# Writing a product straight to bf16, and one exponential call for eight, in an RWKV block with a mixture of experts

**Profile.** One profiled execution on the slowest core, in us unless ns is written; L12 is line 12 of the kernel. 1 busy time (PEld: TensorE's weight loads), 2 busy tenths in 40 slices (PEclk: granted clock), 3 DMA queues, 4 the chain that ended last, 5 costly groups with the idle time before them and its releaser, 6 DMA issues.

```text
span 3086.9 us, 22364 instructions; the slowest of 8 cores (3078.8 to 3086.9 us)
## 1 busy us (share of the span) xinstructions
PE 1858.9 (60%) x7648; PEld 779.9 (25%) x7648; DVE 1387.4 (45%) x2028; ACT 352.7 (11%) x663; POOL 67.9 (2%) x88
## 2 busy tenths in 40 slices
PE   3404404403503168877877878778778778778775
PEld 1101101101201033333333333333333333333332
DVE  4454454455445652235435434434434434434443
ACT  0320230230130000010010010010010000000000
POOL 0000000000001000000000000000000000000000
PEclk8657757756756678988988898889899898889888
DMA  6402401401305300002212212212213203203102
GB/s 140 79 0 55 82 0 27 78 4 27 55 0 70 53 16 7 1 12 37 35 22 40 35 17 46 34 15 47 35 15 48 35 14 48 35 14 48 28 1 109
DMA packets 69200, 112.83 MB, mean 37 GB/s; under 512 B 2480, under 2 KB 37312, under 8 KB 68048
## 3 DMA queue, kind: packets, MB, share of 16 engines
q0 software_dynamic: 63856, 94.50, 19.9%
q1 hardware_dynamic: 5232, 16.91, 1.6%
HBM read 197.28 MB, written 8.52 MB: 67 GB/s over the span
## 4 chain that ended last, share of the span: by engine, by line
PE 48%; DVE 11%; issue 2%; ACT 1%; DVEq 0%; DMA 0%; ACTq 0%; POOLq 0%
PE pc L627 17%; PE pc L653 14%; PE pc L641 14%; DVE sg L696 3%; DVE sg L695 3%; DVE h L697 2%; PE pc L592 2%; PE pc L611 1%; ACT sg L725 1%; PE pc L600 1%; DVE acc L669 1%; DVE h L666 1%; DVE acc L704 0%; DVE sg L678 0%; DVEq L36 0%
## 5 line engine op out<-in xcount | busy, mean ns | idle before, releaser
L627 PE MATMUL pc<-ln2x,wsl 128*128 128x512 bf16 x1920 | 512.0, 432 | 239.7 <-ACT sg L725 238.7
L653 PE MATMUL pc<-h,wsl 128*128 128x512 bf16 x1920 | 452.3, 398 | 132.6 <-DVE h L697 131.7
L695 DVE TENSOR_TENSOR sg<-sg,pc 128x512 f32<-128x512 f32 x240 | 164.8, 687 | 767.0 <-PE pc L641 747.9
L641 PE MATMUL pc<-ln2x,wsl 128*128 128x512 bf16 x1920 | 427.6, 379 | 0.0
L704 DVE TENSOR_TENSOR acc<-acc,pc 128x512 f32<-128x512 f32 x480 | 329.8, 687 | 174.2 <-PE pc L653 135.4
L627 PEld LDWEIGHTS pc<-ln2x,wsl 128*128 128x128 bf16 x1920 | 203.8, 108 | 546.7 <-issue 380.8
L725 ACT ACTIVATE sg<-pc 128x512 f32<-128x512 f32 x240 | 143.4, 597 | 1588.9 <-PE pc L627 1018.1
L327 PE MATMUL pb<-mx,wsla 128*128 128x512 bf16 x768 | 196.4, 423 | 208.9 <-DVE mx L205 100.3
L327 PE MATMUL pb<-sry,wsla 128*128 128x512 bf16 x256 | 63.1, 412 | 407.3 <-DVE sry L244 407.3
L653 PEld LDWEIGHTS pc<-h,wsl 128*128 128x128 bf16 x1920 | 188.0, 101 | 397.0 <-issue 211.9
L641 PEld LDWEIGHTS pc<-ln2x,wsl 128*128 128x128 bf16 x1920 | 187.5, 98 | 230.2
(11 more groups left out here) (118 smaller groups left out, 912.9 us busy)
## 6 DMA issues: line engine op xcount, KB each, us to landing
wsl<-gw POOLq DMA_DIRECT2D x15, 1024.0 KB, 9.5
wsl<-uw POOLq DMA_DIRECT2D x15, 1024.0 KB, 11.1
wsl<-dw POOLq DMA_DIRECT2D x15, 1024.0 KB, 10.5
acc<-x SPq DMA_DIRECT2D x4, 2048.0 KB, 25.1
wsla<-wk POOLq DMA_DIRECT2D x4, 2048.0 KB, 16.0
wsla<-wv POOLq DMA_DIRECT2D x4, 2048.0 KB, 17.4
wsla<-wr POOLq DMA_DIRECT2D x4, 2048.0 KB, 15.4
wsla<-wo POOLq DMA_DIRECT2D x4, 2048.0 KB, 15.5
```

The source lines that it names most:

```text
L627: inst = t.matmul(pc4[tc][:], slot_ap(3 * e)[:, kc, ocI * 128:(ocI + 1) * 128], ln2x[:, kc, 2 + tc * 512: 2 + (tc + 1) * 512], start=(kc = ...
L641: inst = t.matmul(pc4[4 + tc][:], slot_ap(3 * e + 1)[:, kc, ocI * 128:(ocI + 1) * 128], ln2x[:, kc, 2 + tc * 512: 2 + (tc + 1) * 512], sta ...
L653: inst = t.matmul(pc4[(oc % 2) * 4 + tc][:], slot_ap(3 * e + 2)[:, kcI, oc * 128:(oc + 1) * 128], h[:, kcI, tc * 512:(tc + 1) * 512], star ...
L695: VS.do(lambda sl=sl, tc=tc: v.tensor_tensor(sl[:], sl[:], pc4[4 + tc][:], OP.mult))
```

**Old kernel.**

- time, median of 3 runs: 3087.93 us (3086.83 to 3088.3)
- profiled execution: its time, span of the slowest core: 3088.42 us, 3086.9 us
- busy: PE (matmul), DVE (VectorE), ACT (ScalarE): 60%, 45%, 11% of the span
- chain that ended last: PE, DVE, issue, ACT: 48%, 11%, 2%, 1%
- mean granted TensorE clock, slowest core: 0.804

**Task.**

```python
# x: (8, 2048, 1024)
x = x + attn(layernorm(x))          # RWKV-v4 time mixing
x = x + ffn(layernorm(x))           # shared expert + 15 routed experts + identity expert

# attn: xk, xv, xr are mixes of x with x shifted by one step
k = xk @ W_key.T;  v = xv @ W_value.T;  sr = sigmoid(xr @ W_receptance.T)
# WKV scan over time, per channel (written here without its overflow guard):
#   y_t = (P + exp(u + k_t) v_t) / (Q + exp(u + k_t))
#   P <- exp(w) P + exp(k_t) v_t ;  Q <- exp(w) Q + exp(k_t)
return (sr * wkv) @ W_output.T

# ffn: combine = normalised top-2 of softmax(flat @ router_w)
routed = combine[:, 15:16] * flat
for e in range(15):
    y = silu(flat @ gate_w[e]) * (flat @ up_w[e]) @ down_w[e]
    routed = routed + combine[:, e:e+1] * y
gate = causal_conv3(hidden_states, conv_w)
shared = silu(gate) * (hidden_states @ shared_up_w) @ shared_down_w
return shared + routed
```

**Modification.** In the scan, the eight calls that make `e_t` become one call over all eight channel groups; the eight calls for `a_t` stay, since each has its own bias. In the shared expert and in the routed experts, the last product writes `h` in bf16 directly, where before it wrote `sg` in float32 and a cast copied that to `h`. The loads of the attention weights on GpSimd are written as a helper, in the same order and with the same waits; a semaphore is declared that nothing waits for.

```diff
@@ GpSimd, attention weights
-                wsrc = [wk_d, wv_d, wr_d, wo_d]
-                for m in range(4 * NSC):
+                def wload(m):
+                    wsrc = [wk_d, wv_d, wr_d, wo_d]
+                    if m >= 4 * NSC:
+                        return
                     if m >= 2:
                         g.wait_ge(s_pe, MS(f"t:MAT{m - 2}"))
                     g.dma_start(wsl_a[m % 2][:],
                                 wsrc[m % 4].rearrange("(cc p) d -> p cc d", p=128)
                                 ).then_inc(s_dwa if m % 2 == 0 else s_dwb, 16)
...
+                wload(0)
+                wload(1)
+                for s_ in range(NSC):
+                    wload(4 * s_ + 2)
+                    wload(4 * s_ + 3)
+                    wload(4 * s_ + 4)
+                    wload(4 * s_ + 5)
@@ ScalarE, emit_ea
-                    for cc in range(CC):
-                        SS.do(lambda cc=cc, ksl=ksl: s.activation(
-                            e_t[:, cc, :], k_sb[:, cc, ksl], AF.Exp))
+                    SS.do(lambda ksl=ksl: s.activation(e_t[:], k_sb[:, :, ksl], AF.Exp))
                     for cc in range(CC):
                         SS.do(lambda cc=cc, ksl=ksl: s.activation(
                             a_t[:, cc, :], k_sb[:, cc, ksl], AF.Exp, bias=U(cc)))
@@ VectorE, shared expert
-                            VS.do(lambda sl=sl, ocI=ocI: v.tensor_tensor(sl[:], sl[:], pc4[4 + ocI][:], OP.mult))
-                            VS.do(lambda sl=sl, ocI=ocI, tc=tc: v.tensor_copy(
-                                h[:, ocI, tc * 512:(tc + 1) * 512], sl[:]), f"hsh{tc}_{ocI}")
+                            VS.do(lambda sl=sl, ocI=ocI, tc=tc: v.tensor_tensor(
+                                h[:, ocI, tc * 512:(tc + 1) * 512], sl[:], pc4[4 + ocI][:],
+                                OP.mult), f"hsh{tc}_{ocI}")
@@ VectorE, routed experts
                                 VS.do(lambda sl=sl, tc=tc: v.tensor_tensor(sl[:], sl[:], pc4[4 + tc][:], OP.mult))
-                                VS.do(lambda sl=sl, e=e, tc=tc: v.tensor_tensor(sl[:], sl[:], cb[e % 2][:, tc, :], OP.mult))
-                                VS.do(lambda sl=sl, ocI=ocI, tc=tc: v.tensor_copy(
-                                    h[:, ocI, tc * 512:(tc + 1) * 512], sl[:]), f"h{e}_{ocI}_{tc}")
+                                VS.do(lambda sl=sl, e=e, ocI=ocI, tc=tc: v.tensor_tensor(
+                                    h[:, ocI, tc * 512:(tc + 1) * 512], sl[:], cb[e % 2][:, tc, :],
+                                    OP.mult), f"h{e}_{ocI}_{tc}")
```

More of the change, by code:

```diff
@@ L108, in build_one @@
         s_dx2 = [en(nc.semaphore(f"s_dx2{i}")) for i in range(2)]
+        s_gp = en(nc.semaphore("s_gp"))
         s_dc = en(nc.semaphore("s_dc"))
@@ L118, in build_one @@
         SS = ES(None, s_sc, ms, "s")
+        GS = ES(None, s_gp, ms, "g")
         TS_ = ES(None, s_pe, ms, "t", self_sync=False)
@@ L150, in _ @@
             def _(g):
-                g.dma_start(par[:], par_d[:]).then_inc(s_dpar, 16)
-                g.dma_start(id_sb[:], id_d[:]).then_inc(s_dpar, 16)
-                wsrc = [wk_d, wv_d, wr_d, wo_d]
-                for m in range(4 * NSC):
+                GS.eng = g
+                def wload(m):
+                    wsrc = [wk_d, wv_d, wr_d, wo_d]
+                    if m >= 4 * NSC:
+                        return
                     if m >= 2:
@@ L159, in _ @@
                                 ).then_inc(s_dwa if m % 2 == 0 else s_dwb, 16)
+                g.dma_start(par[:], par_d[:]).then_inc(s_dpar, 16)
+                g.dma_start(id_sb[:], id_d[:]).then_inc(s_dpar, 16)
+                wload(0)
[5 more added lines that the diff above has]
+                    wload(4 * s_ + 5)
             @blk.sync
```

**Outcome.** New time over old: 0.9691, so faster.

The changed kernel takes 0.9691 of the time before (95% interval 0.9677 to 0.9704): 2991.9 to 2993.5 us against 3088 us, both taken from executions in which no die ran at a lower clock than the other (the median of all runs of the changed kernel, 3081.9 us, is mostly of such disturbed ones). The profiled execution took 2993.4 us with a span of 2991.9 us.

A forecast was written before the change was run, and what follows sets the result against it. TensorE was taken as the limit in the expert stage, stopping at gate and down blocks; terms of 48, 32, 8.5 and 24 us sum to 112 us, 2976 us, lowered to 2972 us for the clock, range 2925 to 2986 us.

The forecast's parts named there:

- The stops lose the time of the casts: TensorE's stops in the expert stage lose casts: gate 48 us, down 32 us, four shared blocks 8.5 us.
- The merged exponential is on the path: WKV part: one exponential call for eight saves 2 us in each of 12 exposed chunks, 24 us.
- The weight loads: Weight loads moved into a helper keep their order and waits: nothing gained.
- The clock: Gate blocks after a stop: a 4.2 us stop may leave the clock up in some, up to 1.65 us each.
- The forecast's way to slower: Whole gate blocks at half clock, 14.3 us instead of 8.8, 45 times, 247 us, near 3223 us; slower 0.02.

**Why the prediction was wrong, and where it was right.**

The main cause of the gain is that VectorE's chain of operations per tile ends a stop of TensorE, and became 0.53 us shorter: TensorE's stops in the experts lost 87.9 us, and the merged exponentials took another 24.2 us off its wait for the scan. What the forecast had wrong is the clock, which took 17.6 us of these back. The kernel went from 3088 to about 2992 us. With only the casts gone it took 3011.6 us, with only the exponentials merged 3066.6 us, beside 3088.2 us for the kernel before.

- **The stops lose the time of the casts: right.** The forecast took 48 us off the gate stops, 32 off the down stops and 8.5 off the shared expert's. The trace shows 48.8, 31.1 and 8.0. A product that writes bf16 rather than float32 takes 692 ns, as before, so the cast's 427 ns and its gap were pure saving. Of the four casts of a block only two lie ahead of the gate block, since there are two `sg` buffers; counting all four there would have doubled that term.
- **The merged exponential is on the path: right.** The forecast was 24 us over 12 chunks; the scan's end came 24.2 us earlier, and alone this part gave 21.6 us. Its price was read from a ScalarE call of the same size in the trace, 1057 ns, and it measured 1058. Eight calls of 128 elements at 309 ns and one of 1024 at 1058 ns process the same elements, so about 0.2 us goes with each call. The Trainium skill ("ScalarE: Activation LUTs", "Step-by-step: what each stage is for") gives 0.833 ns for an element whatever the function; the trace agrees, (1058 - 309) / 896 = 0.836 ns.
- **The weight loads: right.** Their order and waits were unchanged, and no wait of TensorE for them is among the larger ones.
- **The clock: the step that failed.** The forecast saw that gate blocks after a stop are slow since the clock had fallen, supposed that a shorter stop would leave it up in some of them, moved the time from 2976 down to 2972 us and set the upper end of the range at 2986 us. The sign was wrong. The shorter stop did leave the clock up until the block began in 19 of 45 gate stops (2 of 45 before), but in each of these it fell 0.6 to 1.2 us into the block: no block was spared. The 45 blocks stood at 1.2 GHz for 194.0 us in place of 174.7, the gate and down blocks took 9.8 and 9.0 us longer, and with a smaller loss in the output projection (3.5 us) and a gain in the shared expert (4.7 us) 17.6 us of 112.1 were given back. That left 95 us, and a time 6 us over the range. That it is the clock was shown by giving TensorE extra matmuls through the stops: then it stays at full speed, gate blocks take 427.4 us in both kernels, and the change is worth 112.7 us (2972.8 to 2860.1).
- **What the clock depends on.** Lengthening the gate stops of the changed kernel from 4.21 to 4.74 us, and the down stops by 0.5 us, with one more copy on VectorE per block, cost nothing at all: 32.3 us more of waiting, 31.2 us less in the blocks behind it, span 2991.8 us. In the kernel before the same copy cost 40 us, more than its own 33 us of waiting, since there the gate blocks took 14.4 us more and the down blocks 7.1 us less. For the gate blocks the loss per stop goes 2.10, 1.58, 1.88, 2.20 us over stops of 4.21, 4.74, 5.26 and 5.80 us: it isn't set by the length of the stop. (For the 15 down stops, 6.7 to 9.4 us long, it does fall with the length, from 2.65 to 1.58 us, so there a role of the length stays open.) The traces show what differs: where the clock falls and returns. In the changed kernel it fell between 2.2 us ahead of a gate block and 1.2 us into it, and returned 4.0 to 6.0 us into it; with the copy it fell within 0.6 us of the block's start in 43 of 45 and returned mostly 2.9 to 3.4 us into it. The blocks then stood at 1.2 GHz for 147.4 us in place of 194.0, and half of that difference, 23.3 us, is what they gained (23.1). A change of 0.53 us in each stop thus moves the fall and the return against all blocks at once; that it is the rhythm of stops and blocks as a whole that places them is the likeliest reading, which these four kernels bear out but don't prove. The Trainium skill ("TensorE: Matmul & The Clock Gate", "What's actually happening") says that the hardware watches activity on a clock of its own that doesn't restart with the kernel, so that the moment of the return depends on where in it a matmul lands; the spread from 8.39 to 10.03 us among gate blocks after equal stops in the kernel before agrees. Which rhythm costs least was not derived here, and stays open.
- **The forecast's way to slower** (the clock at half through whole gate blocks, 3223 us) didn't occur: the longest gate block behind a stop was 10.05 us, not 14.3.

The range was also lopsided without a reason from the trace: 51 us of room below the sum of 2976 and 10 above it. The trace before already held gate blocks between 8.4 and 10.0 us behind equal stops; 60 stops that each shift by 0.2 to 0.5 us would move the sum by 12 to 30 us either way, as an estimate from that spread, and the range should have had that on both sides.

**What to carry to other kernels.**

Where one engine's chain per tile ends another's stop, count only the operations ahead of the release, which the number of buffers decides; here each term of the waits was then right to a microsecond. Then treat the clock of TensorE behind each stop as a term of its own, with either sign, sized by the spread of equal blocks in the trace before. When a stop can't be removed, its cost is the wait and the slow start behind it; in this kernel the slow starts of gate and down were (521.8 - 427.4) + (461.3 - 421.5) = 134 us, more than the whole change gave.

**What was not expected of the hardware.**

Useless work paid: the changed kernel with 18 or 29 throwaway matmuls in each stop took 2860.1 us instead of 2992, 4.4% less, with the clock at 1.00 through all its gate and down blocks. And an added copy, worth 0.53 us on VectorE's chain of every block, 60 times, left the changed kernel's span where it was, 2991.8 against 2991.9 us.
